# A four-layer block on one core: time mixing rearranged, routed rows scattered back by token

### What does this kernel compute?

```python
def step(carry, kv):                      # time mixing, per channel, 512 steps
    num, den, norm = carry
    kt, vt = kv
    ct = curr_w + kt
    cn = jnp.maximum(ct, norm)
    e_prev, e_cur = jnp.exp(norm - cn), jnp.exp(ct - cn)
    out = (e_prev * num + e_cur * vt) / (e_prev * den + e_cur)
    dpn = decay + norm
    new_norm = jnp.maximum(dpn, kt)
    e_d, e_k = jnp.exp(dpn - new_norm), jnp.exp(kt - new_norm)
    return ((e_d * num + e_k * vt, e_d * den + e_k, new_norm), out)
# k, v, r are projections of mixes of x and x shifted by one token
out = residual + (sigmoid(r) * wkv) @ Wo.T

# last layer: hidden 1024 shared; 8 experts of hidden 128, best 2 per token
shared_out = (silu(x @ sw1.T) * (x @ sw2.T)) @ sw3.T
h1, h2 = split(einsum('td,ehd->teh', x, w12)); h = silu(h1) * h2
routed_out = einsum('ted,te->td', einsum('teh,edh->ted', h, w3), combine)
```

### What does the change do?

In time mixing the two normalizations of the input get one root per batch. Keys and values are read from PSUM where they lie, the decayed scan's weights are taken from one clipped difference (a relu and an exponential each), the output is written as average + sigmoid(difference - log den) * (v - average), the residual rows are written to PSUM by ScalarE and not multiplied through TensorE, and TensorE turns ten groups of later weights behind the output projection where it turned fifteen around it. Five groups move to expert choice, and its filler turns go from 64 to 45. The buffer in DRAM for routed rows is filled from a zeroed SBUF row, and each row carries two more numbers: its token and its first expert. From them VectorE finds where each routed result belongs, GpSimd scatters every result tile to token order within the loop (23 indirect transfers), and plain transfers read it back. Ten shared steps stand before the loop, the last of them held back to its start; the halves of the next two are placed between the last routed tiles, and the combinations on TensorE come before the last two down projections.

```diff
-        self.turned_early = (range(0, 7), range(7, 11), range(11, 15))
-        self.turned_late = range(15, len(self.all_tiles()))
+        self.turned_early = range(0, 10)
+        self.turned_late = range(10, len(self.all_tiles()))
...
-    def fill_rows(self, sp, rows):
+    def fill_rows(self, sp):
 
         sp.wait_ge(self.f_in, self.f_in_total)
-        for start in range(0, self.rows_dram.shape[0], N):
-            some = min(N, self.rows_dram.shape[0] - start)
-            sp.dma_start(self.rows_dram[start:start + some, :], rows[0:some, :]).then_inc(self.f_in, 16)
-            self.rows_filled += 16
+        sp.wait_ge(self.sem("pool_made"), 12)
+        by_tile = tiles(self.rows_dram)
+        sp.dma_start(by_tile, self.blank.unsqueeze(1).to_broadcast([P, by_tile.shape[1], D + 2])) \
+            .then_inc(self.f_in, 16)
+        self.rows_filled += 16
...
-                pe.wait_ge(v_kept, C * B)
-                pe.wait_ge(xn_ready, NT)
-                add_rows(0)
+                for b in range(B):
+                    project_out(b)
                 pe.wait_ge(r_kept, C * B)
                 pe.wait_ge(core.f_in, core.f_in_total)
-                core.turn_groups(pe, core.turned_early[0], core.turn_banks)
-                project_out(0)
-                core.turn_groups(pe, core.turned_early[1], core.turn_banks)
-                add_rows(1)
-                project_out(1)
-                core.turn_groups(pe, core.turned_early[2], core.turn_banks)
-                idle = core.turned_early[2][0]
-                pe.wait_ge(sem("ffn_w_replaced"), idle + 1)
-                for n in range(STAY_WARM):
-                    nc.tensor.transpose(ps[:, core.turn_banks[idle % len(core.turn_banks)], 0:P], core.ident[:],
-                                        core.ident[:])
+                for n in core.turned_early:
+                    if n >= len(core.turn_banks):
+                        pe.wait_ge(sem("ffn_w_replaced"), n - len(core.turn_banks) + 1)
+                        stay_warm(core.turn_banks[n % len(core.turn_banks)], STAY_WARM)
+                    core.turn_groups(pe, (n,), core.turn_banks)
...
+                def root_both(b):
+                    act.wait_ge(var_half, b + 1)
+                    a(std_both[:, half_of[b]], norm.mv[:, half_of[b], 1], ACT.Sqrt, scale=1.0 + LN_EPS,
+                      bias=eps_squared[:]).then_inc(std_half, 1)
...
-                def keep_projected(i, dst, b, kept):
-                    first = 4 if i == KEY else 0
-                    for o in range(C):
-                        act.wait_ge(proj, C * (B * i + b) + o + 1)
-                        nc.scalar.copy(dst[:, o, b, :], ps[:, first + 2 * b + o, :]).then_inc(kept, 1)
-
-                for b in range(B):
-                    keep_projected(KEY, k, b, k_kept)
-                for b in range(B):
-                    act.wait_ge(d_ready, C * (b + 1))
-                    a(ea[:, :, b], diff[:, :, b], ACT.Relu).then_inc(clipped, 1)
-                    a(eb[:, :, b], diff[:, :, b], ACT.Relu, scale=-1.0).then_inc(clipped, 1)
-                    act.wait_ge(scaled_ready, (C + 1) * (b + 1))
-                    a(ed[:, :, b], ed[:, :, b], ACT.Exp).then_inc(scan_exp, 1)
-                    a(ec[:, :, b], ec[:, :, b], ACT.Exp).then_inc(scan_exp, 1)
-                    keep_projected(VALUE, v, b, v_kept)
-                    act.wait_ge(clipped, 2 * b + 2)
-                    a(ea[:, :, b], ea[:, :, b], ACT.Exp, scale=-1.0).then_inc(cur_prev_exp, 1)
-                    a(eb[:, :, b], eb[:, :, b], ACT.Exp, scale=-1.0).then_inc(cur_prev_exp, 1)
-                act.wait_ge(shift_ready, 1)
-                for t in range(NT):
-                    a(xn[:, t, :], x[:, t, :], ACT.Identity, scale=norm.inv[:, t:t + 1], bias=shift[:, t:t + 1]) \
-                        .then_inc(xn_ready, 1)
...
+                def scan_weights(b):
+                    act.wait_ge(w_turned, 3 + b)
+                    for c in range(C):
+                        act.wait_ge(d_ready, C * b + c + 1)
+                        a(ed[:, c, b], diff[:, c, b], ACT.Relu, scale=-1.0, bias=bound[:, c:c + 1]).then_inc(clipped, 1)
+                        a(ec[:, c, b], diff[:, c, b], ACT.Relu, bias=minus_bound[:, c:c + 1]).then_inc(clipped, 1)
+                    act.wait_ge(clipped, 2 * C * (b + 1))
+                    a(ed[:, :, b], ed[:, :, b], ACT.Exp, scale=-1.0).then_inc(scan_exp, 1)
+                    a(ec[:, :, b], ec[:, :, b], ACT.Exp, scale=-1.0).then_inc(scan_exp, 1)
 
                 def invert(b):
                     act.wait_ge(den_ready, b + 1)
-                    a(ed[:, :, b], ed[:, :, b], ACT.Ln).then_inc(den_inverse, 1)
+                    a(logs[:, :, b], den[:, :, b, :T], ACT.Ln).then_inc(den_inverse, 1)
                     act.wait_ge(den_inverse, 2 * b + 1)
-                    a(ed[:, :, b], ed[:, :, b], ACT.Exp, scale=-1.0).then_inc(den_inverse, 1)
-
-                invert(0)
-                for b in range(B):
+                    a(average[:, :, b], logs[:, :, b], ACT.Exp, scale=-1.0).then_inc(den_inverse, 1)
+
+                def normal_rows(b):
+                    act.wait_ge(v_read, b + 1)
+                    for t in tiles_of[b]:
+                        a(out_rows[:, t, :], x[:, t, :], ACT.Identity, scale=norm.inv[:, t:t + 1], bias=shift[:, t:t + 1]) \
+                            .then_inc(xn_ready, 1)
+
+                def weigh(b):
+                    act.wait_ge(lowered, b + 1)
+                    a(diff[:, :, b], diff[:, :, b], ACT.Sigmoid).then_inc(weight_ready, 1)
...
+                keep_weight(GATE)
+                act.wait_ge(shift_and_bounds, 2)
+                scan_weights(0)
+                keep_weight(OUT)
+                scan_weights(1)
+                invert(0)
                 invert(1)
-                core.keep_groups(act, core.turned_early[1], core.turn_banks)
-                root(5, 0)
-                core.keep_groups(act, core.turned_early[2][:1], core.turn_banks)
-                root(6, 1)
+                weigh(0)
+                gates(0)
+                act.wait_ge(shift_and_bounds, 1)
+                normal_rows(0)
+                weigh(1)
+                normal_rows(1)
+                gates(1)
...
+                def mix_keys(b, c):
+                    V.scalar_tensor_tensor(mixed[:, c, b], xs[:, c, b, :T], rest[:, 0, c:c + 1], swing[:, c, b],
+                                           ALU.mult, ALU.add).then_inc(mix_ready, 1)
...
+                def largest(b):
+                    for c in range(C):
+                        dve.wait_ge(proj, C * b + c + 1)
+                        last = V.tensor_tensor_scan(top[:, c, b, 1:], decay[:, c:c + 1].to_broadcast([P, T]),
+                                                    keys(b)[:, c], BEFORE, ALU.add, ALU.max)
+                    link(last)
+
+                def differences(b):
+                    for c in range(C):
+                        V.scalar_tensor_tensor(diff[:, c, b], keys(b)[:, c], vec[:, BONUS, c:c + 1], top[:, c, b, :T],
+                                               ALU.add, ALU.subtract).then_inc(d_ready, 1)
+
+                def denominators(b):
+                    dve.wait_ge(scan_exp, 2 * b + 2)
+                    for c in range(C):
+                        last = V.tensor_tensor_scan(den[:, c, b, 1:], ec[:, c, b, :], ed[:, c, b, :], 0.0, ALU.mult,
+                                                    ALU.add)
+                    last.then_inc(den_ready, 1)
+
+                def numerators(b):
+                    for c in range(C):
+                        dve.wait_ge(proj, C * (B + b) + c + 1)
+                        link(V.tensor_tensor(mixed[:, c, b], ed[:, c, b], values(b)[:, c], ALU.mult))
+                        last = V.tensor_tensor_scan(num[:, c, b, 1:], ec[:, c, b, :], mixed[:, c, b, :], 0.0,
+                                                    ALU.mult, ALU.add)
+                    link(last)
+
+                def averages(b):
+                    dve.wait_ge(den_inverse, 2 * b + 2)
+                    link(V.tensor_tensor(average[:, :, b], average[:, :, b], num[:, :, b, :T], ALU.mult))
+                    V.tensor_tensor(diff[:, :, b], diff[:, :, b], logs[:, :, b], ALU.subtract).then_inc(lowered, 1)
+                    V.tensor_tensor(swing[:, :, b], values(b), average[:, :, b], ALU.subtract).then_inc(v_read, 1)
+
+                def gated(b):
+                    dve.wait_ge(v_read, b + 1)
+                    dve.wait_ge(weight_ready, b + 1)
+                    link(V.tensor_tensor(swing[:, :, b], swing[:, :, b], diff[:, :, b], ALU.mult))
+                    link(V.tensor_tensor(swing[:, :, b], swing[:, :, b], average[:, :, b], ALU.add))
+                    dve.wait_ge(r_kept, C * (b + 1))
+                    V.tensor_tensor(r[:, :, b], r[:, :, b], swing[:, :, b], ALU.mult).then_inc(rw_ready, 1)
...
```

(163 more changed lines are left out.)

318 lines of the change are left out of this document (157 added, 161 removed).

### What does the profiler show before the change?

The page is one execution under the profiler, slowest core; times in us unless marked ns, Lnnn a source line. Parts: engine busy times, 40 slices in busy tenths (PEclk is TensorE's granted clock), DMA queues, the critical chain, the costliest instruction groups (busy, mean ns, idle before and its releaser), DMA issues. The chain is left out here.

```text
span 443.0 us, 10921 instructions
## 1 busy us (share of the span) xinstructions
PE 385.0 (87%) x4358; PEld 305.8 (69%) x4358; DVE 291.8 (66%) x717; ACT 263.3 (59%) x545; POOL 89.6 (20%) x154
## 2 busy tenths in 40 slices
PE   0999998988679978999977998897999789888993
PEld 0644587978567766898646665686888687776892
DVE  5799988677624557867853577788597445442565
ACT  1869894587445777953553467549555336553533
POOL 5000002770000001300027300030067300001760
PEclk9999999799999988999999999996699979999997
DMA  7798200000000000000000000000012450222332
GB/s 215 226 363 282 83 0 2 1 1 1 0 2 1 3 3 1 4 1 0 1 0 6 4 4 4 3 2 0 0 36 97 156 176 1 96 96 91 96 88 96
DMA packets 18957, 24.89 MB, mean 56 GB/s; under 512 B 2582, under 2 KB 17068, under 8 KB 18860
## 3 DMA queue, kind: packets, MB, share of 16 engines
q1 hardware_dynamic: 17372, 19.99, 14.0%
q0 software_dynamic: 1536, 4.20, 2.9%
HBM read 18.02 MB, written 9.18 MB: 61 GB/s over the span
## 5 line engine op out<-in xcount | busy, mean ns | idle before, releaser
L1605 PE MATMUL ps<-third,ident 128*128 128x160 f32 (+39 forms) x186 | 36.8, 347 | 1.4 <-DVE area L2006 1.1
L1605 PEld LDWEIGHTS ps<-third,ident 128*128 128x128 f32 x186 | 28.6, 190 | 8.8 <-DVE third L1986 4.7
L2583 POOL DMA_INDIRECT stored<-results_dram,slots x16 | 17.5, 1092 | 64.0 <-DMA results_dram<-stored 59.5
L2336 PE MATMUL ps<-xm_r,gate_r 128*128 128x512 f32 x96 | 27.7, 428 | 1.7 <-DVE xm_r L2605 1.0
L1986 DVE TENSOR_TENSOR third<-area 128x124 f32<-128x124 f32 (+15 forms) x31 | 27.7, 895 | 1.0
L1816 ACT ACTIVATE area<-ps,own_side 128x512 f32<-128x512 f32 (+2 forms) x18 | 15.9, 1013 | 20.9 <-PE ps L1584 20.9
L2394 PE MATMUL ps<-routed_up,xm_r 128*128 x138 | 23.7, 310 | 4.6 <-DVE stored L2685 2.1
L2352 PE MATMUL ps<-down_r,hidden_r 128*128 128x256 f32 x192 | 25.8, 286 | 0.6 <-DVE xm L2700 0.4
L2352 PEld LDWEIGHTS ps<-down_r,hidden_r 128*128 128x128 f32 x192 | 24.8, 192 | 2.0 <-issue 0.7
L1874 ACT COPY area<-third 32x128 f32<-32x128 f32 x64 | 18.9, 295 | 12.1 <-DVE third L2047 10.9
L2336 PE MATMUL ps<-xm_r,up_r 128*128 128x512 f32 x96 | 25.8, 406 | 0.0
(11 more groups left out here) (399 smaller groups left out, 987.4 us busy)
## 6 DMA issues: line engine op xcount, KB each, us to landing
stored<-in_L_ffn_sw_dram SPq DMA_DIRECT2D x3, 1024.0 KB
stored<-in_L_ffn_w_dram SPq DMA_DIRECT2D x1, 2048.0 KB
results_dram<-stored SPq DMA_DIRECT2D x2, 1024.0 KB, 5.1
stored<-rows_dram SPq DMA_DIRECT2D x1, 1920.0 KB, 10.1
x<-L_attn_hidden_state_dram SPq DMA_DIRECT2D x4, 256.0 KB, 3.6
out_dram<-x SPq DMA_DIRECT2D x4, 256.0 KB, 2.2
rows_dram<-L_attn_hidden_state_dram SPq DMA_DIRECT2D x1, 896.0 KB
stored<-rows_dram SPq DMA_DIRECT2D x1, 768.0 KB, 5.0
```

What stands on the lines that cost most here:

```text
L1605: last = nc.tensor.matmul(summed_rows(run, start, run[1], j + 1), ident[:], new_terms(j, start, run[1]), start=False, stop=True, skip_grou ...
L2336: last = nc.tensor.matmul(ps[:, bank + which, :], w[:, wp, c, a, :], xm_r[:, xp, c, b * T:(b + 1) * T], start=i == 0, stop=i == C * len(PR ...
L2583: nc.gpsimd.indirect_dma_start(found[:, k, t, :], None, core.results_dram, bass.IndirectOffsetOnAxis(slots[:, k, t:t + 1], 0)) \
```

### What were the times without the change?

| | before |
|---|---|
| median of 3 runs (lowest to highest) | 442.78 us (441.16 to 450.79) |
| the profiled execution, its time | 444.93 us |
| its span in the trace | 443.0 us |
| mean granted TensorE clock | 0.956 |
| TensorE matmul busy (PE) | 385.0 us, 87% |
| VectorE busy (DVE) | 291.8 us, 66% |
| ScalarE busy (ACT) | 263.3 us, 59% |
| GpSimd busy (POOL) | 89.6 us, 20% |

### What happened to the run time?

| | before | after |
|---|---|---|
| median (lowest to highest) | 442.67 us (441.16 to 450.79) | 422.73 us (419.99 to 427.45) |
| span of the profiled execution | 443.0 us | 425.3 us |
| time mixing, start to the next stage's root | 76.72 us | 66.47 us |
| expert choice | 38.61 us | 38.60 us |
| delta attention (code unchanged) | 183.88 us | 187.13 us |

The medians differ by 19.9 us.

What follows compares the result with a forecast made beforehand. VectorE was taken to bound time mixing and TensorE the routed mixture: 442.8 - 9 (time mixing) + 1.5 (moved groups) - 6 (mixture) = 429.3 us. Predicted 429.5 us, range 422 to 437.

Steps and rivals of the forecast that it cites:

- the results' way home: End of the mixture: replacing the serial indirect gathers on GpSimd gives nothing, since the last chain is TensorE's.
- VectorE is the bound, ten passes become seven per batch: Time mixing: six 1.22 us passes and 2.8 us of decay differences go, 1.4 us of key products come: 8.7 us.
- the two key products: Time mixing, VectorE: two added key products of some 0.7 us each, counted as 1.4 us against the gain.
- The 1 us for the roots: Time mixing: one root per batch in place of two removes part of 2.8 us of waiting, say 1 us.
- TensorE's second place: Time mixing: projections done near 52 us, just before VectorE's new end near 54 us, so 9 of 9.7 us count.
- The five moved weight groups: Expert choice: five weight groups moved there cost ScalarE and TensorE about 1.5 us later.
- The mixture: 6 us expected: Routed mixture, TensorE the bound: the held-back tenth block and interleaving save 6 us together, the end tail nothing.
- a tenth block held back for the wait: Before the routed loop: a tenth shared block takes most of 3.7 us of TensorE idle time and perhaps 1.5 of clock.
- interleaving: Around the routed loop's end, where TensorE works 8.69 in 10: interleaving saves about 1 us.
- The clock: Before the routed loop, at a granted clock of 0.66: the held-back tenth block gains perhaps 1.5 us of clock.
- The strongest way to slower: Scatters finish after the loop, TensorE's combination waits some 10 us, lower clock costs another 10: 448 us; slower 0.04.
- fewer filler turns: Part of the slower case: fewer filler turns in time mixing lower the clock for another 10 us.

### Why was the prediction right, and where its sizes were off?

The forecast was 429.5 us, 13 us faster, in a range of 422 to 437 us; 422.73 us was measured, 20 us faster, which is 0.7 us inside the range's lower end. The direction and both places were right. Three errors pointed the same way: time mixing won 1.25 us more than expected, the mixture 4.7 us more, and a cost of 1.5 us did not come. One step was wrong: that the results' way home gives nothing.

**The main cause.** The kernel is faster because the bounding engine of each changed stage lost work or waiting. VectorE in time mixing had 9.2 us less to do and 1 us less idle time, and the stage shrank by 10.25 us. In the mixture, 5.7 us of TensorE's blocks moved from behind the routed loop to its start and its end, where TensorE had waited, and the results came home during the loop instead of behind it. With the same 730 instructions TensorE's idle time fell from 19.6 to 14.6 us, and its busy time from 124.2 to 118.5 us as the granted clock of the stage rose from 0.91 to 0.96, 10.7 us together; 0.8 us of that lies ahead of every moved block and is no merit of the change, since this stretch took 49.0 to 52.4 us in seven executions, of the old and the new mixture alike. The mixture lasted 142.5 and 143.8 us in two executions of the old one and 131.3 to 133.7 us in four of the new one. With the new time mixing alone the kernel took 434.7 us, with the new mixture alone 434.5 us, against 443.5 us before.

**Time mixing: 9 us expected, 10.25 us measured.** The step "VectorE is the bound, ten passes become seven per batch" held. Six passes of 1.22 us, the decay differences of 2.8 us and the two key products of 0.49 us each give 9.1 us; its busy time to the last gated product fell from 53.93 to 44.69 us. I had put the key products at 0.7 us. Putting six such passes back, with nothing else changed, lengthened the stage by 6.9 us for 7.3 us of work, 5.5 us through VectorE and 1.4 us through output products that TensorE then ran more slowly after an idle time of 7.33 us. That shows VectorE as the bound of the new kernel. For the old one it is argued: between the first scan and the last gated product TensorE was busy 41.69 of 41.77 us and VectorE 40.53, but TensorE had ended the gate projections at 51.9 us and then turned later weights. Up to the last gated product the change took out 8.0 us of TensorE's work as well, and no run took away only one of the two. The Trainium skill, in "VectorE: DVE Perf Modes", section on the TRN2 errata, gives (N + 151) / 0.96 ns for an fp32 `tensor_tensor`, which is 1224 ns for 1024 elements, by that page; this case's trace agrees with 1225 ns. For 512 elements with one operand in PSUM the trace has 665 ns, where the formula gives 691 ns. The same page's perf-mode tier table says that an fp32 `tensor_scalar` runs at twice the rate of a `tensor_tensor`; the trace agrees, as far as it goes: 512 elements took 486 ns against these 665 ns, the fixed part of each included.

**The 1 us for the roots was luck.** The forecast took it as a part of 2.8 us of waiting. That figure stands on the line of the root itself, which is ScalarE's, so it is ScalarE's idle time and not that of the bounding VectorE. VectorE waited 1.1 us for roots before its last gated product, and after the change its list of waits there has none; but it lost other waits too and won new ones (1.3 us for the inverse, 1.2 us for the scaled rows), and the net of all is the 1 us.

**The order of the start was not seen.** The first scan begins at 15.11 us, 6.8 us before its old time of 21.95 us, since the keys of batch 0 no longer wait for all the turning and copying. I had not counted this. It is no gain on top of the 10.25 us but two thirds of it: up to the first scan VectorE has 3.8 us less work (13.4 to 9.6 us) and 3.0 us less idle time, behind it 5.4 us less work but 2.1 us more idle time. With the keys put back behind the turns the first scan began 4.6 us later, and the stage ended 3.3 us later, though every VectorE pass was as in the new kernel.

**TensorE's second place.** The forecast counted 9 of its 9.7 us, because the projections, done near 52 us, would come just before VectorE's end near 54 us. They ended at 48.8 us and the last gated product at 53.53 us, so there were 4.7 us of room, and nothing had to be taken off.

**The five moved weight groups: 1.5 us expected, none seen.** Expert choice lasted 38.61 and 38.60 us. The groups, each four turns, took the place of 19 of 64 filler turns, and ScalarE's work there rose from 24.96 to 27.70 us, while TensorE's longest wait for it stayed 1.5 us. The forecast had counted busy time on engines whose time there is filled with idle turns. The stage varies too much to exclude a cost of 1 us: the old form lasted 37.4 us in another execution, at a granted clock of 0.95 against 0.91, and the new form 38.4 to 39.6 us.

**The mixture: 6 us expected, 10.7 us measured.** Beside the 0.8 us ahead of the moved blocks there are three places:
- Before the loop I expected 5.2 us from a tenth block held back for the wait. The stretch there took 0.2 us less with 4.3 us more work in it, so 4.5 us. With nine blocks before the loop the wait for rows grew from 1.0 to 3.3 us and the stage by 5.9 us; behind the loop it took 35.2 and not 30.9 us, the length of one block, and ahead of the sixth tile nothing was saved for it.
- In the loop and at its end I expected 1 us from interleaving, read from one window with TensorE at 8.69 of 10. The stretch took 2.1 us less with 1.4 us more work, so 3.5 us. Half of that is not interleaving: with the interleaved half blocks in place but the gathers of before, the stretch took 40.5 us, against 40.9 before and 38.8 after. So interleaving gave about 1.8 us (0.4 us less time, 1.4 us more work) and the results' way home 1.7 us, which the forecast had put at nothing. It shows in TensorE's waits for VectorE within the loop: 2.1 to 3.1 us in the three kernels that gather, 0.5 to 0.9 us in the five that scatter. Why is not shown.
- Behind the loop another 1.9 us went (7.6 us less time, 5.7 us less work): 0.66 us is the wait behind the last routed product, which the half blocks now fill, and 0.8 us is the tail behind TensorE's last product (7.6 to 6.8 us), which now follows down projections and not combinations.

**The gather was judged wrongly.** I said that replacing the serial gathers gives nothing, because the last chain was TensorE's. In the old order nothing waited for them: seven blocks behind the loop covered the gathers, which were issued from 407.6 to 429.7 us. But they had little room left. The last four belong to the last combination products, which started at 433.5 us; a gather there landed 2.6 to 4.0 us after its start, so the last one, started at 428.3 us, was home by 430.9 to 432.3 us, by my estimate, 1.2 to 2.6 us ahead. With the gathers put back into the new kernel the mixture took 142.0 and not 133.1 us, 8.9 us longer: the loop 1.7 us more, and the part behind it 9.0 us more, with 4.9 us of waiting on TensorE and the combination products at about the low clock (the stretch ahead was 1.8 us shorter by chance). A chain off the critical path with so little room forbids moving much out from over it; the scatters within the loop are what let the tenth block leave the end. So the gains within the mixture are not a sum of independent terms.

**The clock.** I allowed 1.5 us for it. The routed products took 1.64 us for six after a wait for rows and 0.88 us without; eight combination products took 3.78 us after a wait of 2.68 us, and 1.89 us in the kernel before. These are factors of 1.9 and 2.0, as between 1.2 and 2.4 GHz. At the start of the loop the first two sets of routed products and the down products behind them took 5.4 us before and 3.4 us after, so the clock there was worth some 2 us. The Trainium skill, in "TensorE: Matmul & The Clock Gate", Part 1, calls these the only two levels of this gate, the low one the default until activity lifts it; the matmul durations in these traces agree.

**The strongest way to slower,** results that come later than TensorE wants them, did not occur: the last read-backs were issued at about 401 us and took 2.7 to 5.5 us to land, and the combinations began at 412.2 us. Nor did fewer filler turns cost clock: the granted clock was 1.00 in time mixing and 0.91 in expert choice, before and after.

### What carries over to other kernels?

Find the bounding engine of the stage, count its passes at the trace's price, and put some back to test it: here 7.3 us of VectorE work put back cost 6.9 us. Read on whose line a waiting time stands before counting it for the bounding engine. Before calling a chain off the critical path harmless, compare the landing of each of its transfers with the moment it is wanted: with only 1 to 3 us of room it became the next wall as soon as the work above it was moved. Judge a change of a few microseconds by the length of its own stage when an unchanged stage varies by more than the effect.

### What did the runs show of the hardware that was not expected?

Delta attention, with the same instructions in all eight kernels, took 180.95, 183.2, 183.9, 184.0, 185.5, 186.7, 187.1 and 192.0 us. VectorE's and ScalarE's busy time in it stayed within 0.4 us (116.0 to 116.4 and 109.5 to 109.9 us), while the granted clock went from 1.00 through 0.95 to 0.92 and TensorE's busy time from 160.0 to 172.3 us. So an unchanged stage moved by 11 us, as much as either half of this change, and in the traces only TensorE's clock and busy time move with it; why the clock differed is not shown. The longest, in the windows view:

```profile
105.13:297.13 192.00, 172.34 (x3128) 133.07 (x3129) 116.30 (x263) 109.88 (x208) 26.91 (x26) 0.92 0.01 2
```

It is the kernel with nine blocks before the loop, in an execution of 438.06 us; its four other executions took 429.61 to 432.14 us. Without it and the profiled execution of after the range is 180.95 to 186.7 us. Its counterpart, 180.95 us at a clock of 1.00, is shown with the run that has the keys behind the turns.
